# Attention and routing kernel: where GpSimd forms the products, where the expert numbers lie, and the order of a few small steps

## The chip, the cores and the metric

One core of one Trainium2 chip runs one launch. The metric is the device time of that launch in microseconds (us). A run's difference from another is read as a ratio; about 2% is what a single comparison here tells from no change.

## What is computed

The layer has two parts. The first is a cross-attention of a long-convolution kind: for each of 32 heads of 8 channels, the outer product of a context with itself is convolved along 512 positions with the head's kernel and contracted with the normalised input.

```python
kv = einsum('bhil,bhjl->bijhl', k_, v_)              # k = v = ctx (8, 256, 512), head_dim 8
y = irfft(rfft(kv, 1024) * rfft(ssm_kernel, 1024))[..., :512]
out = y + kv * D[None, None, None, :, None]
out = einsum('bijhl,bhil->bjhl', out, q_)            # q = layernorm(x)
x = x + out
```

The second is a mixture of 32 experts over 2048 tokens of 512 channels, four experts a token:

```python
probs = softmax(h @ router_w.T); rw, sel = top_k(probs, 4); rw = rw / sum(rw)
for e in experts:                                    # h = layernorm(x)
    acc += where(sel == e, rw, 0).sum(-1)[:, None] * ((silu(h @ gate_e.T) * (h @ up_e.T)) @ down_e.T)
x = x + acc
```

## The kernel before, in words

The kernel has two stages. In the **attention stage** a loop runs over 16 tiles `i` of 128 tokens; a tile holds two heads (`hp` 0 and 1) of all eight batches. All engines run the same loop, each with its own order of work, and semaphores join them.

- GpSimd, `make_kv(i, hp)`: five multiplications, SBUF to SBUF, form a head's products of context channels: four of 128x256 (L462) and one of 128x128 (L466). They go to a ring of four buffers `kv`; in iteration `i` it makes both heads of tile `i + 1` and then, for tile `i - 3`, copies the token numbers (L474) and issues four indirect DMAs that scatter the rows of `xn2` to their experts' regions (L480).
- TensorE, `conv(i, hp, lo)`: the convolution as triangular products with a Toeplitz matrix (L547), four blocks `lo` into the four banks of `Y`; blocks 0 and 1 are three products, blocks 2 and 3 are seven. `Y` has one copy: block pair `lo // 2` waits until VectorE has read that pair for the head before (`s_prod`). Between them stand the transposes of q (L536), of the attention (L556), of `xn2` (L565), the router's products (L573) and the rank of each token among its expert's tokens (`rank`, L580 and L581, written to `p_rank` in PSUM).
- VectorE, one head: per pair of banks `straight` (L961), `wrapped` (L968) and `opposite` (L974), each a product of `Y` in PSUM with `qT` in SBUF; then `sum_head`, four additions within SBUF (L983, L986, L989, L994). The small steps of the routing stand between the products: the maxima and their indices of the logits, the cast of the indices to floats (`index_to_float`, L1020), `one_hot` (L1025), `mark_chosen` (L1033), and for tile `i - 3` the ranks (`pick_rows` L1040 and L1041, `sum_rows` L1046, `keep_rows` L1052, whose `row_u` GpSimd's scatter waits for). The reciprocals of the standard deviations (L942) stand after the first `straight` of a tile and after the last `opposite`.
- ScalarE: layernorm of the tile two ahead and of the tile behind, copies out of PSUM, and the exponentials of the top four logits (`exp_top`, with a table load each, as the square root has).
- SyncE loads contexts and Toeplitz bands two tiles ahead, once the convolution of the buffer's last user is done.

After a short tail of routing (tables of tiles and experts), the **expert stage** runs the tiles of 128 rows that the scatter filled. Nothing of it is edited.

A semaphore wait stands in an engine's own order: what is behind it on that engine waits too.

Of the kernel before, what the change touches and what calls it, by code (L numbers as in the profile page):

```python
# [79 lines left out]
def build(nc, x, ctx_t, taps, skip_d, router_t, weights, down_rest, out):  # L80
    ctx = ExitStack()
    with ctx:
# [112 lines left out]
        p_count = p_small[:, 2 * E:3 * E]  # L195
        p_tab = p_attn[0:1, 0:4 * P]
# [22 lines left out]
        s_index_f = sem("s_index_f")  # L219
# [197 lines left out]
        def _(pool):  # L417
# [51 lines left out]
            def scatter(i, m):  # L469
# [7 lines left out]
                pool.wait_ge(s_rows, i + 1)  # L477
                hold(pool, s_pool_held)
                for k in range(TOPK):
# [14 lines left out]
            for i in range(NT - 3, NT):  # L494
                scatter(i, i % XN_RING)
# [32 lines left out]
        def _(pe):  # L528
# [47 lines left out]
            def rank(i):  # L576


                pe.wait_ge(s_hot, i + 1)
                nc.tensor.matmul(p_rank, upper[:, :], chosen[:, :], start=True, stop=False)  # L580
# [35 lines left out]
            pe.wait_ge(s_rows, NT)  # L616
# [107 lines left out]
        def _(act):  # L724
# [56 lines left out]
            def exp_top(i):  # L781
# [3 lines left out]
                if is_at_least(i, 1):  # L785
                    act.wait_ge(s_rows, i)
# [26 lines left out]
            def body(i, m):  # L813
# [11 lines left out]
                if is_at_least(i, 1):  # L825
                    deviation2(i - 1)
                    make_xn2(i - 1, (m - 1) % XN_RING)
                if is_at_least(i, 2) and has_next(i):
                    exp_top(i - 2)
# [4 lines left out]
            exp_top(NT - 3)  # L834
# [85 lines left out]
        def _(dve):  # L920
# [57 lines left out]
            def sum_head(i, hp):  # L978
                def slots(first, count):
                    return terms[hp][:, :, first * HD:(first + count) * HD]  # L980

                dve.wait_ge(s_prod, (i * HPT + hp + 1) * NPB)
                v.tensor_tensor(slots(4, 4), slots(0, 4), slots(4, 4), ALU.add).then_inc(s_quarter, 1)  # L983
                dve.wait_ge(s_quarter, i * HPT + hp + 1)
                hold(dve, s_dve_held)
                v.tensor_tensor(slots(4, 2), slots(4, 2), slots(6, 2), ALU.add).then_inc(s_half, 1)  # L986
                dve.wait_ge(s_half, i * HPT + hp + 1)
                hold(dve, s_dve_held)
                v.tensor_tensor(slots(4, 1), slots(4, 1), slots(5, 1), ALU.add).then_inc(s_whole, 1)  # L989
# [4 lines left out]
                v.tensor_tensor(attnT[:, :, hp, :], slots(4, 1), slots(8, 1), ALU.add).then_inc(s_attn, 1)  # L994
# [41 lines left out]
            def pick_rows(i):  # L1036
                dve.wait_ge(s_exp, i + 1)
                v.reciprocal(top_r[:, :], top_sum[:, :]).then_inc(s_top_r, 1)
                dve.wait_ge(s_rank, i + 1)
                v.tensor_tensor(hot_row[:, :, :], hot[:, :, :], p_rank.unsqueeze(1).broadcast_to([P, TOPK, E]), ALU.mult).then_inc(s_hot_row, 1)  # L1040
                v.tensor_tensor(chosen_before[:, :], chosen_before[:, :], chosen[:, :], ALU.add)  # L1041

            def sum_rows(i, m):
# [3 lines left out]
                dve.wait_ge(s_top_r, i + 1)  # L1047
                v.tensor_tensor(xn2[:, m, WEIGHT:WEIGHT + TOPK], top_e[:, :], top_r[:, 0:1].broadcast_to([P, TOPK]), ALU.mult)
# [24 lines left out]
            reciprocal(0, mv1, s_std1, s_ln1)  # L1073
            v.memset(terms[1][:, :, :], 0.0).then_inc(s_terms0, 1)
            dve.wait_ge(s_terms0, HPT)
            dve.wait_ge(s_setup, SETUP)

            def body(i, m):
# [3 lines left out]
                if has_next(i):  # L1082
# [200 lines left out]
```

## Time and profile before

| what | value |
| --- | --- |
| three runs, median (lowest to highest) | 656.92 us (654.33 to 666.63) |
| the profiled execution: time, span | 650.46 us, 648.8 us |
| mean granted TensorE clock in it | 0.943 |
| busy in the span: PE, VectorE, ScalarE, GpSimd | 85%, 75%, 60%, 49% |
| first and last tile of the attention stage begin on VectorE | 14.09 us and 249.09 us |
| first load of the expert stage's rows | 290.63 us |

The shares are means over two stages with different limits, so they don't say what holds the attention stage; for that the tiles are read one by one, from one first `straight` to the next.

### The profile page before, as it was taken

The page shows a single profiled execution, that of the slowest core. Times are in us where ns is not written, and L with a number is a line of the kernel's source. Part 1 is how long each engine was busy: PE and PEld are TensorE (multiplying, and loading weights), DVE is VectorE, ACT ScalarE, POOL GpSimd, SP SyncE. Part 2 cuts the span into 40 slices and gives each one's busy share as a digit, 9 for nine tenths or more (in the row PEclk, how much of TensorE's full clock was granted, in tenths as well). Part 3 has the DMA queues.
Part 4 walks back from the last instruction along what each step waited for, and adds up shares of the span by engine and source line. Part 5 has one row for each costly group of instructions (what it writes and reads, how often), then busy time and mean ns, then how long its engine had stood idle before and what let it go on. Part 6 is the DMA issues. An engine that isn't in the chain of part 4 may idle for free.

```text
span 648.8 us, 15082 instructions
## 1 busy us (share of the span) xinstructions
PE 551.2 (85%) x2882; PEld 464.3 (72%) x2883; DVE 486.6 (75%) x1293; ACT 389.6 (60%) x852; POOL 315.4 (49%) x343
## 2 busy tenths in 40 slices
PE   4898788888888888527999999999999999999980
PEld 2567566666666766416988888888888888888860
DVE  3888989999999899466767887777777777667730
ACT  4356556765656645713767776676767666766640
POOL 6745667776767673430233543342424352434332
PEclk9999899989998999558999999999999999999995
DMA  5557675565556543226789999989989799979665
GB/s 192 171 159 269 239 226 195 193 205 174 205 175 206 190 178 131 115 108 210 223 221 264 271 268 262 226 244 219 260 217 294 186 256 231 266 206 268 112 129 65
DMA packets 55365, 133.50 MB, mean 206 GB/s; under 512 B 6369, under 2 KB 10593, under 8 KB 51233
## 3 DMA queue, kind: packets, MB, share of 16 engines
q1 hardware_dynamic: 26448, 71.84, 32.9%
q0 software_dynamic: 16640, 38.28, 27.1%
q10 hardware_dynamic: 12240, 22.98, 11.6%
q8 instruction: 12, 0.20, 0.1%
q14 instruction: 25, 0.20, 0.1%
HBM read 79.75 MB, written 53.33 MB: 205 GB/s over the span
## 4 chain that ended last, share of the span: by engine, by line
PE 22%; issue 9%; DVE 6%; DMA 6%; ACTq 5%; ACT 4%; DVEq 2%; POOLq 1%; POOL 1%
PE Y L659 11%; PE bank L686 7%; DMA out<-kv,row_now 6%; DVE w_gu L1058 3%; ACT w_gu L796 3%; PE Y L649 2%; ACTq L873 2%; PE bank L679 1%; DVEq L1229 1%; ACT kv L870 1%; POOL out L510 1%; POOLq L503 1%; ACTq L802 1%; DVE hidT L1211 1%; ACTq L890 0%
## 5 line engine op out<-in xcount | busy, mean ns | idle before, releaser
L510 POOL DMA_INDIRECT out<-kv,row_now x80 | 129.9, 1624 | 224.8 <-DMA out<-kv,row_now 128.0
L659 PE MATMUL Y<-w_gu,xtT 128*128 x960 | 188.1, 345 | 2.2 <-DVE w_gu L1058 1.2
L547 PE MATMUL Y<-kv,toep 128*128 128x288 f32 x640 | 174.7, 426 | 3.3 <-DVE terms L974 1.8
L659 PEld LDWEIGHTS Y<-w_gu,xtT 128*128 128x128 f32 x960 | 164.1, 189 | 4.9 <-issue 4.1
L547 PEld LDWEIGHTS Y<-kv,toep 128*128 128x128 f32 x640 | 122.1, 198 | 37.9 <-issue 3.7
L686 PE MATMUL bank<-w_dn,hidT 128*128 x400 | 126.4, 418 | 10.1 <-issue 4.7
L462 POOL TENSOR_TENSOR kv<-ctx_sb 128x256 f32<-128x256 f32 x128 | 97.6, 793 | 28.0 <-DMA ctx_sb<-ctx_t 27.8
L480 POOL DMA_INDIRECT slot_rows<-xn,row_u x64 | 65.8, 1028 | 70.4 <-DVE row_u L1052 52.7
L686 PEld LDWEIGHTS bank<-w_dn,hidT 128*128 128x128 f32 x400 | 66.6, 188 | 22.4 <-issue 17.0
L1058 DVE TENSOR_TENSOR w_gu<-raw,w_gu (+1 forms) x64 | 58.6, 956 | 27.0 <-ACT w_gu L796 26.3
L1207 DVE TENSOR_TENSOR xtT<-Y,xtT 128x512 fp32r<-128x512 f32 x81 | 55.8, 689 | 27.9 <-ACT xtT L856 27.9
L862 ACT ACTIVATE hidT<-bank 128x256 fp32r<-128x256 f32 x80 | 30.1, 377 | 63.1 <-DVE picked L1218 50.9
L796 ACT ACTIVATE w_gu<-raw (+1 forms) x64 | 50.6, 838 | 20.0 <-issue 17.0
L856 ACT ACTIVATE xtT<-Y 128x512 fp32r<-128x512 f32 x81 | 47.8, 591 | 16.4 <-PE Y L649 16.4
L870 ACT ACTIVATE kv<-bank,tile_weight 128x512 f32<-128x512 f32 x80 | 54.6, 682 | 0.2 <-issue 0.2
L649 PE MATMUL Y<-ident,kv 128*128 128x128 f32 x324 | 49.5, 276 | 5.4 <-DMA kv<-slot_rows 5.4
L649 PEld LDWEIGHTS Y<-ident,kv 128*128 128x128 f32 x324 | 40.7, 142 | 16.5 <-issue 5.4
L961 DVE TENSOR_TENSOR terms<-Y,qT 128x512 f32<-128x512 f32 x64 | 43.5, 679 | 8.6 <-PE Y L547 8.0
L738 ACT ACTIVATE mv<-mv 128x1 f32<-128x1 f32 x32 | 9.4, 294 | 65.0 <-DVE mv L942 65.0
L536 PE MATMUL bank<-ident,xn 128*128 128x128 f32 x64 | 12.4, 324 | 40.3 <-ACT xn L741 40.3
L1211 DVE TENSOR_TENSOR hidT<-bank,hidT 128x256 fp32r<-128x256 f32 x80 | 33.6, 421 | 15.0 <-ACT hidT L862 14.9
L983 DVE TENSOR_TENSOR terms<-terms 128x1024 f32<-128x1024 f32 x32 | 41.6, 1301 | 0.1
(136 smaller groups left out, 751.4 us busy)
## 6 DMA issues: line engine op xcount, KB each, us to landing
raw<-weights SPq DMA_DIRECT2D x32, 1024.0 KB, 5.8
kv<-slot_rows ACTq DMA_DIRECT2D x85, 264.0 KB, 6.0
toep<-taps_d SPq DMA_DIRECT2D x32, 256.0 KB, 3.7
slot_rows<-pad_rows SPq DMA_DIRECT2D x8, 792.0 KB, 5.3
ctx_sb<-ctx_t SPq DMA_DIRECT2D x32, 192.0 KB, 2.7
out<-xr SPq DMA_DIRECT2D x16, 256.0 KB, 5.2
raw<-down_rest SPq DMA_DIRECT2D x32, 128.0 KB, 6.4
slot_rows<-pad_rows SPq DMA_DIRECT2D x6, 528.0 KB, 5.0
```

Of the source, the lines that this page charges most:

```text
L462: g.tensor_tensor(kv[n][:, c, 0:HALF * HC].rearrange("p (d b i) -> p d b i", d=HALF, b=B), base, shifted, ALU.mult)
L480: g.indirect_dma_start(out=slot_rows[:, :], out_offset=bass.IndirectOffsetOnAxis(ap=row_u[m][:, k:k + 1], axis=0), in_=xn2[:, m, :], in_of ...
L510: g.indirect_dma_start(out=out[:, :], out_offset=bass.IndirectOffsetOnAxis(ap=row_now[u][:, 0:1], axis=0), in_=yt[u][:, :], in_offset=None ...
L547: mm = nc.tensor.matmul(Y[:, lo, 0:NPAIR], toep[par * HPT + hp][:, (lo - m) * P:(lo - m + 1) * P], kv[par * HPT + hp][:, m, :], start=(m = ...
L649: mm = nc.tensor.transpose(bank[u % 2][:, c * P:(c + 1) * P], xt[u][:, c * P:(c + 1) * P], ident[:, :])
L659: return nc.tensor.matmul(o, xtT[u % 2][x_part][:, c * P:(c + 1) * P], w_gu[w_part][:, bass.ds(slot, 1), c * GU:(c + 1) * GU].rearrange("p ...
L686: return nc.tensor.matmul(bank[6 + u % 2][:, :], hidT[u % 2][h_part][:, c * P:(c + 1) * P], w_dn[w_part][:, bass.ds(slot, 1), c * L:(c + 1 ...
L796: nc.scalar.activation(one(w_gu[HI], slot)[:, half], one(raw, e % RING)[:, half], ACT.Copy).then_inc(s_gu_hi, 1)
L856: nc.scalar.activation(xtT[u % 2][HI][:, :], bank[u % 2][:, :], ACT.Copy).then_inc(s_xt_hi, 1)
L870: nc.scalar.activation(yt[u][:, :], bank[6 + u % 2][:, :], ACT.Copy, scale=tile_weight[:, bass.ds(t, 1)]).then_inc(s_yt, 1)
L1058: ins = v.tensor_tensor(one(w_gu[LO], slot)[:, half], one(raw, e % RING)[:, half], one(w_gu[HI], slot)[:, half].bitcast(F32), ALU.subtract)
L1207: v.tensor_tensor(xtT[u % 2][LO][:, :], bank[u % 2][:, :], xtT[u % 2][HI][:, :].bitcast(F32), ALU.subtract).then_inc(s_xt_lo, 1)
```

## The change

Five edits, all in the attention stage and its tail.

1. GpSimd's `make_kv(i, hp)` also waits for `s_attn >= (i - 1) * 2 + hp`, from tile 1's second head on: the first head of tile `i + 1` waits until VectorE has summed the second head of tile `i - 1`, the second until it has summed the first head of tile `i`. The scatter is parted: token copy, waits and two DMAs between the two heads' products, two DMAs behind the second.
2. The expert numbers are copied once into PSUM (`p_iota`), and `one_hot` reads them there.
3. On TensorE `rank(i - 3)` stands behind all four blocks of the first head instead of between blocks 1 and 2. `chosen_before` gets a semaphore of its own and is added to behind `keep_rows`.
4. The reciprocal for `xn1` moves from behind the next tile's first `straight` to the end of the tile; before the loop tile 1's reciprocal is taken ahead of the second `terms` memset. The reciprocal and the product that make the routing weights move from `pick_rows` and `sum_rows` into the sums of the tile before (`invert_sum`, `scale_weights`), with `s_weights`.
5. On ScalarE `exp_top(i - 2)` stands ahead of `make_xn2(i - 1)` in every tile, the last one too, where it stood behind the loop.

```diff
             def make_kv(i, hp, par):
                 n = par * HPT + hp
+                if is_at_least(i, 2) or (i, hp) == (1, 1):
+                    pool.wait_ge(s_attn, (i - 1) * HPT + hp)
                 pool.wait_ge(s_ctx[n], (i - par) * (16 // 2) + 16)
...
                 if has_next(i):
                     make_kv(i + 1, 0, 1 - par)
+                if is_at_least(i, 3):
+                    fill_row(i - 3, (m - 3) % XN_RING)
+                    scatter((m - 3) % XN_RING, range(TOPK // 2))
+                if has_next(i):
                     make_kv(i + 1, 1, 1 - par)
                 if is_at_least(i, 3):
-                    scatter(i - 3, (m - 3) % XN_RING)
+                    scatter((m - 3) % XN_RING, range(TOPK // 2, TOPK))
...
-                conv(i, 0, 0, par)
-                conv(i, 0, 1, par)
+                for lo in range(NL):
+                    conv(i, 0, lo, par)
                 if is_at_least(i, 3):
                     rank(i - 3)
-                conv(i, 0, 2, par)
-                conv(i, 0, 3, par)
...
                     deviation2(i - 1)
+                if is_at_least(i, 2):
+                    exp_top(i - 2)
+                if is_at_least(i, 1):
                     make_xn2(i - 1, (m - 1) % XN_RING)
-                if is_at_least(i, 2) and has_next(i):
-                    exp_top(i - 2)
...
-                v.tensor_tensor(hot[:, :, :], expert_iota[:, :].unsqueeze(1).broadcast_to([P, TOPK, E]),
+                v.tensor_tensor(hot[:, :, :], p_iota.unsqueeze(1).broadcast_to([P, TOPK, E]),
...
             reciprocal(0, mv1, s_std1, s_ln1)
+            dve.wait_ge(s_xn1, 1)
+            reciprocal(1, mv1, s_std1, s_ln1)
             v.memset(terms[1][:, :, :], 0.0).then_inc(s_terms0, 1)
             dve.wait_ge(s_terms0, HPT)
             dve.wait_ge(s_setup, SETUP)
+            v.tensor_copy(p_iota, expert_iota[:, :]).then_inc(s_iota, 1)
+            dve.wait_ge(s_iota, 1)
...
                 straight(i, par, 0, 0)
-                if has_next(i):
-                    reciprocal(i + 1, mv1, s_std1, s_ln1)
                 wrapped(par, 0, 0)
...
                     keep_rows(i - 3, (m - 3) % XN_RING)
-                sum_head(i, 0)
+                    add_chosen(i - 3)
+                quarter(i, 0)
+                half(i, 0)
+                whole(i, 0)
+                finish(i, 0)
...
-                sum_head(i, 1)
+                if not isinstance(i, int) or i < NT - 2:
+                    reciprocal(i + 2, mv1, s_std1, s_ln1)
+                quarter(i, 1)
+                half(i, 1)
+                if before2:
+                    invert_sum(i - 2)
+                whole(i, 1)
+                if before2:
+                    scale_weights(i - 2, (m - 2) % XN_RING)
+                finish(i, 1)
```

## Rows read from the trace of the kernel before

**Rows 1.** Windows by tile: length, then busy us (count) by engine, PEclk, DMA share.

```profile
58.46:75.64 17.18, 13.02 (x68) 10.20 (x66) 16.22 (x36) 10.17 (x22) 13.62 (x20) 1.00 0.77 265
...
108.54:123.70 15.16, 12.67 (x65) 10.21 (x64) 14.00 (x36) 10.17 (x22) 11.62 (x16) 1.00 0.57 191
...
138.87:156.47 17.60, 14.68 (x64) 11.33 (x64) 16.26 (x37) 10.17 (x22) 12.85 (x18) 0.90 0.54 178
...
235.25:249.09 13.84, 11.65 (x59) 9.47 (x60) 12.87 (x36) 8.22 (x16) 6.04 (x9) 1.00 0.26 102
```

**Rows 2.** Groups of VectorE: count, busy us, mean ns, idle before.

```profile
L986 DVE TENSOR_TENSOR terms<-terms 128x512 f32<-128x512 f32 x32 | 29.4, 920 | 4.8 <-DVE terms L983 0.9
L994 DVE TENSOR_TENSOR attnT<-terms 128x256 f32<-128x256 f32 x32 | 16.9, 527 | 7.6 <-PE bank L556 3.9 <-DVE terms L989 0.2
...
L1025 DVE TENSOR_TENSOR hot<-expert_iota,xn 128x128 f32<-128x128 f32 x16 | 10.6, 660 | 0.3
...
L1020 DVE CAST xn<-top_i 128x4 f32<-128x4 uint32 x16 | 5.5, 343 | 0.3
```

**Rows 3.** Single lines on VectorE: shortest, median and longest ns.

```profile
L961 DVE TENSOR_TENSOR terms<-Y,qT x64: 671/677/693, 14.1 to 258.0; 128x512 f32<-128x512 f32 x64
...
L986 DVE TENSOR_TENSOR terms<-terms x32: 691/693/3029, 20.7 to 261.0; 128x512 f32<-128x512 f32 x32
...
L994 DVE TENSOR_TENSOR attnT<-terms x32: 424/427/860, 22.3 to 262.4; 128x256 f32<-128x256 f32 x32
...
L1025 DVE TENSOR_TENSOR hot<-expert_iota,xn x16: 291/305/2369, 52.0 to 276.1; 128x128 f32<-128x128 f32 x16
...
L1020 DVE CAST xn<-top_i x16: 159/168/2200, 51.7 to 275.7; 128x4 f32<-128x4 uint32 x16
```

**Rows 4.** Timeline of VectorE in tile 14, which has no products beside it.

```profile
235.25 0.68 DVE L961 TENSOR_TENSOR terms<-Y,qT 128x512 f32<-128x512 f32 x1
...
236.64 0.26 DVE L1040 TENSOR_TENSOR hot_row<-hot,bank 128x128 f32<-128x128 f32 x1
...
238.46 0.15 DVE L1052 CAST row_u<-row_f 128x4 uint32<-128x4 f32 x1
...
241.33 0.42 DVE L994 TENSOR_TENSOR attnT<-terms 128x256 f32<-128x256 f32 x1
...
242.38 0.67 DVE L961 TENSOR_TENSOR terms<-Y,qT 128x512 f32<-128x512 f32 x1
...
243.60 0.16 DVE L1020 CAST xn<-top_i 128x4 f32<-128x4 uint32 x1
...
245.99 1.22 DVE L983 TENSOR_TENSOR terms<-terms 128x1024 f32<-128x1024 f32 x1
```

**Rows 5.** Timeline of VectorE and GpSimd side by side, in three tiles.

```profile
85.04 2.36 POOL L462 TENSOR_TENSOR kv<-ctx_sb 128x256 f32<-128x256 f32 x4
85.23 2.20 DVE L1020 CAST xn<-top_i 128x4 f32<-128x4 uint32 x1
...
119.48 1.33 DVE L983 TENSOR_TENSOR terms<-terms 128x1024 f32<-128x1024 f32 x1
...
239.51 1.17 POOL L480 DMA_INDIRECT slot_rows<-xn,row_u  x1 [2.59 <-DVE row_u L1052]
...
240.98 1.07 POOL L480 DMA_INDIRECT slot_rows<-xn,row_u  x1 [0.30 <-issue]
```

**Rows 6.** Timeline of VectorE at the start.

```profile
7.14 1.98 DVE L1074 MEMSET terms<- 128x2304 f32 x1 [0.43 <-issue]
...
16.52 0.17 DVE L942 RECIPROCAL mv<-mv 128x1 f32<-128x1 f32 x1 [1.73 <-ACT mv L735]
```

**Rows 7.** Timeline of TensorE in tile 14: rank, then blocks 2 and 3.

```profile
245.76 0.39 PE L581 MATMUL bank<-chosen_before,ones 128*128 128x32 f32 x2
...
246.00 3.66 PE L547 MATMUL Y<-kv,toep 128*128 128x288 f32 x14
```

**Rows 8.** Timeline of ScalarE in the last tile.

```profile
261.36 1.28 ACT L788 ACT_TABLE_LOAD   x1
```

More of the change, by code:

```diff
@@ L195, in build @@
         p_count = p_small[:, 2 * E:3 * E]
+        p_iota = p_small[:, 3 * E:4 * E]
         p_tab = p_attn[0:1, 0:4 * P]
@@ L477, in scatter @@
                 pool.wait_ge(s_rows, i + 1)
+                pool.wait_ge(s_weights, i + 1)
                 hold(pool, s_pool_held)
-                for k in range(TOPK):
+            def scatter(m, copies):
+                for k in copies:
                     g.indirect_dma_start(out=slot_rows[:, :],
@@ L494, in _ @@
             for i in range(NT - 3, NT):
-                scatter(i, i % XN_RING)
+                fill_row(i, i % XN_RING)
+                scatter(i % XN_RING, range(TOPK))
             def add_rows(t, u):
@@ L976, in opposite, with slots, quarter, half @@
                                 q_part(par, hp, pair, HALF, [[HALF, 2], [QB, 2 * B], [1, HALF]]), ALU.mult).then_inc(s_prod, 1)
-            def sum_head(i, hp):
-                def slots(first, count):
-                    return terms[hp][:, :, first * HD:(first + count) * HD]
+            def slots(hp, first, count):
+                return terms[hp][:, :, first * HD:(first + count) * HD]
+            def quarter(i, hp):
                 dve.wait_ge(s_prod, (i * HPT + hp + 1) * NPB)
-                v.tensor_tensor(slots(4, 4), slots(0, 4), slots(4, 4), ALU.add).then_inc(s_quarter, 1)
+                v.tensor_tensor(slots(hp, 4, 4), slots(hp, 0, 4), slots(hp, 4, 4), ALU.add).then_inc(s_quarter, 1)
+            def half(i, hp):
                 dve.wait_ge(s_quarter, i * HPT + hp + 1)
                 hold(dve, s_dve_held)
-                v.tensor_tensor(slots(4, 2), slots(4, 2), slots(6, 2), ALU.add).then_inc(s_half, 1)
+                v.tensor_tensor(slots(hp, 4, 2), slots(hp, 4, 2), slots(hp, 6, 2), ALU.add).then_inc(s_half, 1)
+            def whole(i, hp):
                 dve.wait_ge(s_half, i * HPT + hp + 1)
                 hold(dve, s_dve_held)
-                v.tensor_tensor(slots(4, 1), slots(4, 1), slots(5, 1), ALU.add).then_inc(s_whole, 1)
+                v.tensor_tensor(slots(hp, 4, 1), slots(hp, 4, 1), slots(hp, 5, 1), ALU.add).then_inc(s_whole, 1)
+            def finish(i, hp):
                 if is_at_least(i, 1):
@@ L1033, in mark_chosen, with invert_sum, scale_weights, pick_rows @@
                 v.tensor_reduce(chosen[:, :], hot[:, :, :].rearrange("p k e -> p e k"), AX.X, ALU.add).then_inc(s_hot, 1)
-            def pick_rows(i):
+            def invert_sum(i):
                 dve.wait_ge(s_exp, i + 1)
                 v.reciprocal(top_r[:, :], top_sum[:, :]).then_inc(s_top_r, 1)
+            def scale_weights(i, m):
+                dve.wait_ge(s_top_r, i + 1)
+                if is_at_least(i, XN_RING):
+                    dve.wait_ge(s_scatter[m], scattered(i, m))
+                hold(dve, s_dve_held)
+                v.tensor_tensor(xn2[:, m, WEIGHT:WEIGHT + TOPK], top_e[:, :], top_r[:, 0:1].broadcast_to([P, TOPK]), ALU.mult).then_inc(s_weights, 1)
+            def pick_rows(i):
                 dve.wait_ge(s_rank, i + 1)
                 v.tensor_tensor(hot_row[:, :, :], hot[:, :, :], p_rank.unsqueeze(1).broadcast_to([P, TOPK, E]), ALU.mult).then_inc(s_hot_row, 1)
-                v.tensor_tensor(chosen_before[:, :], chosen_before[:, :], chosen[:, :], ALU.add)
-            def sum_rows(i, m):
+            def add_chosen(i):
+                v.tensor_tensor(chosen_before[:, :], chosen_before[:, :], chosen[:, :], ALU.add).then_inc(s_chosen_before, 1)
+            def sum_rows(i):
                 dve.wait_ge(s_hot_row, i + 1)
@@ L1119, in _ @@
             pick_rows(NT - 3)
-            sum_rows(NT - 3, (NT - 3) % XN_RING)
+            sum_rows(NT - 3)
+            add_chosen(NT - 3)
             keep_rows(NT - 3, (NT - 3) % XN_RING)
@@ L1129, in _ @@
                     reciprocal(NT - 1, mv2, s_std2, s_ln2)
+                invert_sum(i)
                 pick_rows(i)
-                sum_rows(i, m)
+                scale_weights(i, m)
+                sum_rows(i)
+                add_chosen(i)
                 keep_rows(i, m)
```

18 lines of the change are left out of this document (9 added, 9 removed).

## Prediction

> **What bounds the kernel now.** I first read the windows by tile, cut from one tile's first `straight` to the next [rows 1]. Between 58.46 and 235.25 us eleven tiles (3 to 13) take 176.8 us, 16.07 each; but six of them take 15.2 to 15.4 us, one 15.9 and four 17.2 to 17.7 (one or two of each kind stand there). Tile 14, which has all of VectorE's work and no products of GpSimd, takes 13.84. In that tile VectorE is busy 12.87 of 13.84 us, TensorE 11.65, ScalarE 8.22, GpSimd 6.04: VectorE's own order sets the length, the rest being the short gaps between dependent additions.
>
> Second, the groups of VectorE against the shortest of each line [rows 2, 3]. Four operations that work within SBUF take longer than they need: L986 32 x (920 - 691) = 7.3 us, L994 32 x (527 - 424) = 3.3, L1025 16 x (660 - 291) = 5.9, L1020 16 x (343 - 159) = 2.9; 19.4 us together. L961, which reads PSUM and SBUF, spreads from 671 to 693 ns whatever GpSimd does. Third, the timeline of both engines [rows 5]: a cast of 0.16 us that began 0.19 us after a run of GpSimd's four large products took 2.20 us and ended with the run, at 87.4; an addition of 1.22 us [rows 4] took 1.33 and came in between two of the products. So the attention stage is bound by VectorE, and what VectorE loses is lost to GpSimd's products at operations within SBUF.
>
> **Edit 1 and 2, the products and the expert numbers.** All steady times below count from a tile's first `straight`, by tile 14 [rows 4]: `hot_row` is due at 1.39, `row_u` at 3.21, the first head's last addition from 6.08 to 6.50, the second head's `straight` at 7.13, the cast at 8.35, the second head's first addition at 10.74, the next tile at 13.84.
>
> The first head's products now start when the last addition of the tile before ends, about 0.1 to 0.3 with the semaphore. Four large ones take 2.36 [rows 5], the small one about 0.45, an estimate from its share of the elements: done at about 3.1, just when the first additions are due. Their excess is gone but for 0 to 0.2 us a tile. Behind them GpSimd waits for `row_u`; before, the first DMA came 0.90 after `row_u` had ended and the second ended 2.54 later [rows 4, 5], so at 6.80. Queued behind the new wait is the second head's run: it starts at 6.8, not at 6.5 when the addition ends, and its large products end at 9.16. TensorE, which needs them, gets to the second head's next convolution half a tile later, so this wait costs it nothing; if GpSimd were 5 us late it would cost the difference.
>
> In 6.80 to 9.16 VectorE reads PSUM, with two exceptions. `one_hot` now has one operand in PSUM; `hot_row`, of the same size and with the same kind of operands, takes 0.26 us [rows 4], so its 5.9 us of excess goes. The cast L1020 stays: SBUF to SBUF, due at 8.35, inside the run. By the cast of 85.23 it waits for the run's end, 9.16, and is done at 9.19 in place of 8.51: 0.68 us. The bounds are 0 (the run ends earlier) and 2.04 (2.20 - 0.16, a run that begins just ahead of it). I take 0.65, since the row shows this very instruction.
>
> The Trainium skill, SBUF — State Buffer, § Who interferes with whom, says that VectorE and GpSimd share a pair of ports as an exclusive lock held for one whole instruction, and that a cast can be among the operations that take it. The addition at 119.48 agrees; the cast that sat out four products does not. By the rule the cast would wait for one product at most; that is the second rival.
>
> **Edit 3, rank.** `rank` takes no less time, but it starts behind blocks 2 and 3 of the first head, which may start when the tile before has read its last bank, some 3.1 us before its end (its last additions begin at 10.74 of 13.84). They take 3.66 us and rank about 0.5 [rows 7]: done at about 1.1, where `hot_row` waits for it at 1.39 less the two reciprocals that leave. Cover 0.2 us; price of its loss, the lateness itself, because `straight` of the second pair stands behind `hot_row`. In exchange blocks 2 and 3 start some 0.4 earlier; they don't bind (TensorE is busy 11.65 of 13.84) [rows 1]. Zero, with 0 to 0.6 a tile for the range.
>
> **Edit 4, reciprocals and weights.** The same count of instructions. Two of them fall into the idle gaps between the additions; a gain of about 0.1 a tile, which I set against the 0 to 0.2 above. The xn1 reciprocal a third of a tile earlier lets q come earlier; TensorE's waits for it are hidden in tile 14, so zero.
>
> At the start it costs. `reciprocal(1)` now stands ahead of the second memset, and it had to wait until 16.52 for ScalarE's deviation of tile 1 [rows 6]. Behind it on VectorE: the memset (0.43 idle and 1.98, so 19.10), the copy to PSUM with its own wait (0.3 to 0.4, between the small casts and the products of this size), and only then the first `straight`, at about 19.5 in place of 14.09; TensorE waits for that in turn, since `Y` has one copy. The first `straight` had waited before for the same reciprocal right behind itself, so the loss at the next product is about 3.4 (16.6 to 20.1). What is given back: tiles 0 to 2 took 44.4 us. A bare head is 2.65 us of products (3.21 less small steps, estimate) and 3.10 of additions (10.74 to 13.84): tile 0 some 11.6, tile 1 with the addition of x 12.3, tile 2 with the maxima and a delayed cast 13.6. Tile 3 then starts at 57.0 in place of 58.46: a gain of 1.5, with -1.5 (TensorE at 1.2 GHz there) to +2.5 as bounds.
>
> **Edit 5, exponentials.** Inside the loop ScalarE waited for a reciprocal where it now does them: 10.2 of 15.2 us busy in a full tile [rows 1], zero. In the last tile they now come ahead of the last-but-one `xn2`: a table load of 1.28 [rows 8] and three small steps, some 1.8 us, of which TensorE's wait for the last attention hides 0.6. Cost 1.2; bounds 0 and 2.
>
> **The sum.** A steady tile becomes 13.84 + 0.65 = 14.5; eleven take 159.5 in place of 176.8: 17.3 saved. First tiles 1.5 saved, tile 14 about 0.1, tail 1.2 lost; the expert stage is only shifted. Saved 17.7: the profiled 650.46 us becomes 632.8. The three runs' median is 656.92, 1.0% above that execution; by the same factor the forecast is **639 us**.
>
> **Rivals.** (a) The cast waits for one product or escapes: half a product's time, about 0.3, or nothing, so 14.1 or 13.84 a tile, 4 to 7 us better: 632 to 635. For it: the 1.33 us addition. Against: the cast's own row.
> (b) TensorE or the run's start slips: `hot_row` waits for a late rank, or the first head's products overrun into the additions, 0.4 to 0.8 us a tile: 11 x 0.6 = 6.6 us worse, 646. For: covers of 0.2 us at both places. Against: TensorE is idle for 2.5 of 15.16 us in the tile of 108.54, at a granted clock of 1.00 [rows 1], so it has room for the lateness.
> (c) The change doesn't separate the engines at all, because waits and DMAs move a run onto the additions again: 16 us a tile as now, no gain, and start and tail cost 2 to 3: 657 to 660. Against: the places above.
> (d) Slower: the second run begins late enough that the cast meets its head. Then it loses 2 us in every tile, TensorE starves behind it, and the clock falls to its lower level for part of the tile, as in 138.87 to 156.47, 17.60 us at a mean of 0.90 [rows 1]. It decides when the run begins within some 0.3 us before 8.35, that is if GpSimd's first two copies end 1.4 us later than I have them. Then 11 x 17.5 = 192.5, 15.7 lost, less 0.3 net at the ends: 666, or 672 against the median.
>
> **How the numbers follow.** Forecast 0.48; (a) 0.18; (b) 0.18; (c) 0.08; (d) 0.06; 0.02 for what I don't see. Two in ten may be left out: the upper part of (b), (c) and (d), and the far end of (a); with the start's and tail's bounds that gives 629 to 651. Two per cent, about what a measurement of this kernel tells from no change, is 643.8: the forecast mostly, (a) and a little of (b) lie below, 0.65; the rest of (b), the poorer end of the forecast and (c) between, 0.27; above 670 lie (d) and what I don't see, 0.08.
>
> **What would show it.** Steady tiles of 14.3 to 14.7 with L986, L994, L1025 at their shortest and L1020 near 0.8 us; `hot_row` without idle time; the first `straight` at 19 to 20 us; GpSimd's second run starting 6.5 to 7 us into a tile; the last attention transposes a microsecond behind the additions. The forecast is wrong if the cast stays at 0.16 or reaches 2, if additions still meet products, or if VectorE idles on TensorE by more than 0.3 us a tile.

## The result and the profile after

| | before | changed |
| --- | --- | --- |
| median of 4 runs (lowest to highest) | 659.62 us (654.33 to 666.63) | 636.42 us (634.04 to 637.7) |
| ratio, 95% interval | | 0.967 [0.9587, 0.9753] |
| the profiled execution: time, span | 650.46, 648.8 us | 637.06, 635.3 us |
| first `straight`; start of tile 3, 14, 15 | 14.09; 58.46, 235.25, 249.09 | 20.02; 58.72, 220.75, 235.28 |
| mean of tiles 3 to 13 | 16.07 us | 14.73 us |
| expert stage, from its first load to the end | 358.2 us | 358.3 us |

The forecast of 639 us lies 2.6 above the median, and the steady tile of 14.5 us lies 0.2 below the one measured. The two profiled executions differ by 13.4 us, the medians by 23.2, where the forecast saved 17.7 in the profile. The profile of before is among that kernel's shortest executions (nineteen runs of it, beside the experiments, went from 652 to 686 us), so the comparison below goes by the attention stage in the profiles. The expert stage, which nothing edits, took 358 to 369 us in the profiles and 385 in one, and totals carry that along.

The windows by tile, cut at the first `straight` as in [rows 1] (length, then busy us and count by engine, granted clock, DMA share, GB/s), show tiles 3, 7, 8, 10 and 14 of the changed kernel:

```profile
58.72:73.32 14.60, 12.80 (x66) 9.98 (x65) 13.89 (x36) 10.07 (x22) 9.86 (x15) 1.00 0.75 217
117.20:131.85 14.65, 12.76 (x59) 9.96 (x58) 13.94 (x36) 10.10 (x22) 9.95 (x15) 0.88 0.63 213
131.85:147.44 15.59, 14.19 (x71) 11.03 (x71) 13.90 (x37) 10.06 (x22) 9.93 (x15) 1.00 0.55 179
162.42:176.94 14.52, 12.67 (x64) 9.72 (x63) 13.81 (x36) 10.06 (x22) 9.95 (x15) 1.00 0.58 202
220.75:235.28 14.53, 12.81 (x66) 9.99 (x65) 13.83 (x36) 7.24 (x15) 10.80 (x16) 1.00 0.28 111
```

The tiles of 17.2 to 17.7 us are gone; one of 15.59 is left. VectorE is busy for 13.8 to 13.9 us in all of them. In the groups of VectorE (count, busy us, mean ns, idle before), against [rows 2]:

```profile
L1000 DVE TENSOR_TENSOR terms<-terms 128x512 f32<-128x512 f32 x32 | 22.1, 692 | 4.7 <-DVE terms L995 0.9
L1038 DVE CAST xn<-top_i 128x4 f32<-128x4 uint32 x16 | 16.4, 1027 | 0.3
L1012 DVE TENSOR_TENSOR attnT<-terms 128x256 f32<-128x256 f32 x32 | 13.6, 426 | 3.4 <-issue 0.2 <-DVE terms L1005 0.2
L1043 DVE TENSOR_TENSOR hot<-bank,xn 128x128 f32<-128x128 f32 x16 | 4.7, 292 | 0.3
```

Additions and `one_hot` run at their shortest (920 to 692 ns, 527 to 426, 660 to 292). The cast went the other way, from 343 ns to 1027: 16.4 us in all, against some 2.6 at 160 ns each. The timeline of both engines in tile 10 shows why (start, duration, engine, line):

```profile
168.27 0.42 DVE L1012 TENSOR_TENSOR attnT<-terms 128x256 f32<-128x256 f32 x1
...
169.01 2.36 POOL L466 TENSOR_TENSOR kv<-ctx_sb 128x256 f32<-128x256 f32 x4
...
170.54 1.27 DVE L1038 CAST xn<-top_i 128x4 f32<-128x4 uint32 x1
...
171.32 0.45 POOL L470 TENSOR_TENSOR kv<-ctx_sb 128x128 f32<-128x128 f32 x1
...
171.72 0.28 DVE L986 TENSOR_TENSOR terms<-Y,qT 128x128 f32<-128x128 f32 x1
```

The second head's run starts 6.59 us into the tile. The cast starts 1.53 into the run and ends at 171.81, not with the four large products (171.37) but with the small one (171.77), and `opposite`, which TensorE needs for the next convolution, stands behind it. At the start the timeline of VectorE, against [rows 6]:

```profile
17.19 0.17 DVE L954 RECIPROCAL mv<-mv 128x1 f32<-128x1 f32 x1 [10.41 <-ACT mv L747]
17.78 1.98 DVE L1103 MEMSET terms<- 128x2304 f32 x1 [0.43 <-issue]
19.79 0.20 DVE L1106 COPY bank<-expert_iota 128x32 f32<-128x32 f32 x1
20.02 0.69 DVE L973 TENSOR_TENSOR terms<-Y,qT 128x512 f32<-128x512 f32 x1
```

The memset and the copy stand behind the reciprocal that ScalarE held up, as drawn in the forecast, 0.5 us later. The wait list of TensorE (what it waited for, us in total, times, longest) is the other view that matters, first of before:

```profile
PE bank L536 <- ACT xn L741: 40.3, 16, 8.2
```

and of the changed kernel, where L548 is the same transpose of q:

```profile
PE Y L559 <- DVE terms L986: 25.0, 16, 2.1
PE bank L548 <- ACT xn L753: 8.8, 2, 8.3
```

Without the one long wait at the start, before waits 32.1 us in 15 tiles for `xn1`, 2.1 a tile; the changed kernel 0.5 in all. It waits instead for `opposite`, up to 2.1 us.

### The profile page after: what moved, and what is told of

It reads as the page before. It is cut to its first block, busy times and chain, and to the rows that moved or that the text cites. A ratio compares the mean times of both kernels' runs of the same rounds, so it can differ in the third digit from the quotient of the medians.

```text
span 635.3 us, 15144 instructions
## 1 busy us (share of the span) xinstructions
PE 546.2 (86%) x2882; PEld 458.6 (72%) x2883; DVE 475.4 (75%) x1294; ACT 388.2 (61%) x852; POOL 292.0 (46%) x343
## 4 chain that ended last, share of the span: by engine, by line
PE 21%; DMA 10%; issue 9%; DVE 5%; ACTq 4%; ACT 4%; DVEq 2%; POOLq 2%; POOL 1%
PE Y L671 10%; DMA out<-kv,row_now 10%; PE bank L698 7%; DVE w_gu L1085 2%; ACT w_gu L808 2%; PE Y L661 2%; ACTq L885 2%; PE bank L691 1%; POOLq L515 1%; POOL out L522 1%; DVEq L1275 1%; ACT kv L882 1%; DMA kv<-slot_rows 0%; ACTq L814 0%; DVE hidT L1257 0%
## 5 line engine op out<-in xcount | busy, mean ns | idle before, releaser
L559 PEld LDWEIGHTS Y<-kv,toep 128*128 128x128 f32 x640 | 120.2, 195 | 70.1 <-DVE terms L986 23.8
L466 POOL TENSOR_TENSOR kv<-ctx_sb 128x256 f32<-128x256 f32 x128 | 75.4, 622 | 65.4 <-DVE attnT L1012 59.8
L487 POOL DMA_INDIRECT slot_rows<-xn,row_u x64 | 67.3, 1052 | 42.5 <-issue 17.0
L698 PEld LDWEIGHTS bank<-w_dn,hidT 128*128 128x128 f32 x400 | 66.6, 188 | 23.0 <-issue 17.3
L661 PEld LDWEIGHTS Y<-ident,kv 128*128 128x128 f32 x324 | 40.7, 142 | 16.9 <-issue 5.6
L742 ACT ACTIVATE junk<-xr 128x512 f32<-128x512 f32 (+1 forms) x32 | 20.3, 634 | 34.0 <-DVE xr L1017 26.9
L1279 DVE TENSOR_TENSOR hid<-gate,Y 128x192 f32<-128x192 f32 x80 | 28.1, 351 | 16.3 <-ACT gate L907 9.8
L995 DVE TENSOR_TENSOR terms<-terms 128x1024 f32<-128x1024 f32 x32 | 39.2, 1224 | 0.1
```

The source lines that it names most:

```text
L466: g.tensor_tensor(kv[n][:, c, 0:HALF * HC].rearrange("p (d b i) -> p d b i", d=HALF, b=B), base, shifted, ALU.mult)
L487: g.indirect_dma_start(out=slot_rows[:, :], out_offset=bass.IndirectOffsetOnAxis(ap=row_u[m][:, k:k + 1], axis=0), in_=xn2[:, m, :], in_of ...
L559: mm = nc.tensor.matmul(Y[:, lo, 0:NPAIR], toep[par * HPT + hp][:, (lo - m) * P:(lo - m + 1) * P], kv[par * HPT + hp][:, m, :], start=(m = ...
L661: mm = nc.tensor.transpose(bank[u % 2][:, c * P:(c + 1) * P], xt[u][:, c * P:(c + 1) * P], ident[:, :])
L698: return nc.tensor.matmul(bank[6 + u % 2][:, :], hidT[u % 2][h_part][:, c * P:(c + 1) * P], w_dn[w_part][:, bass.ds(slot, 1), c * L:(c + 1 ...
```

## Experiments

Places of the profiles of all kernels (us; the mean is that of tiles 3 to 13):

| kernel | first `straight` | tile 3 | mean tile | tile 15 |
| --- | --- | --- | --- | --- |
| before | 14.09 | 58.46 | 16.07 | 249.09 |
| before + parted scatter | 14.06 | 59.20 | 15.61 | 245.38 |
| before + edit 3 | 13.99 | 60.04 | 15.91 | 248.93 |
| before + `xn1` reciprocal early (of edit 4) | 14.13 | 58.44 | 14.95 | 236.57 |
| before + edits 1, 2 | 14.11 | 55.36 | 15.23 | 237.95 |
| before + edits 3 to 5 | 19.03 | 59.80 | 14.83 | 236.35 |
| changed | 20.02 | 58.72 | 14.73 | 235.28 |
| changed, `one_hot` from SBUF | 19.77 | 58.57 | 14.73 | 235.14 |
| changed, without GpSimd's wait | 19.27 | 58.86 | 14.90 | 236.90 |
| changed, start parted | 14.35 | 58.10 | 14.70 | 234.34 |
| changed, cast late | 19.34 | 57.69 | 13.67 | 221.85 |
| both of these | 14.00 | 58.30 | 13.65 | 222.34 |
| cast late, start as before | 14.01 | 54.28 | 13.69 | 218.74 |
| the same without GpSimd's wait | 14.18 | 57.35 | 16.22 | 250.61 |

### The wait alone: changed kernel without it

```diff
             def make_kv(i, hp, par):
                 n = par * HPT + hp
-                if is_at_least(i, 2) or (i, hp) == (1, 1):
-                    pool.wait_ge(s_attn, (i - 1) * HPT + hp)
```

> The changed kernel without GpSimd's wait for s_attn; all else of the change stays, the parted scatter and the expert numbers in PSUM too. Theory (the gain comes from keeping the products out of VectorE's additions): products meet additions and casts again, steady tiles of 15.2 to 17.5 us, L995 to L1012 above their shortest again, 12 to 20 us slower than the changed kernel, ratio to the kernel before 0.985 to 1.005. Rival (the gain comes from the order of the small steps, rank, reciprocals and exponentials): steady tiles stay at 14.5 to 14.8 and the ratio at 0.965 to 0.975.

Measured: 642.93 us, 0.9803 [0.9687, 0.9919] of before. The theory that this wait is worth 12 to 20 us falls: ten of the eleven tiles take 14.75 to 14.86 and one 16.18, a mean of 14.90 for 14.73. (The median is 6.5 us above the changed kernel's; in the profiles 1.6 us of the difference lie ahead of tile 15 and 5.8 in the expert stage, 364.1 for 358.3.) The timeline of a tile, GpSimd's two runs and what they meet:

```profile
155.46 2.35 POOL L464 TENSOR_TENSOR kv<-ctx_sb 128x256 f32<-128x256 f32 x4
...
156.97 0.87 DVE L1036 CAST xn<-top_i 128x4 f32<-128x4 uint32 x1
157.78 0.45 POOL L468 TENSOR_TENSOR kv<-ctx_sb 128x128 f32<-128x128 f32 x1
...
160.70 3.49 POOL L464 TENSOR_TENSOR kv<-ctx_sb 128x256 f32<-128x256 f32 x4
161.23 0.88 DVE L998 TENSOR_TENSOR terms<-terms 128x512 f32<-128x512 f32 x1
162.26 0.62 DVE L1003 TENSOR_TENSOR terms<-terms 128x256 f32<-128x256 f32 x1
```

The second head's run starts 6.60 us into its tile without the wait too: it stands behind the two DMAs of the parted scatter, and those wait for `row_u`. The other run lies on additions again, but they come in between its products and lose 0.2 us each, while the products stretch from 2.36 to 3.49. In the tile of 16.18 an addition begins 0.10 us behind the head of the run instead, and takes 2.96 us for 0.42. The cast ends with the four large products here and loses less, 0.7 us.

### Products and numbers alone: before with edits 1 and 2

```diff
+                if is_at_least(i, 2) or (i, hp) == (1, 1):
+                    pool.wait_ge(s_attn, (i - 1) * HPT + hp)
...
-                v.tensor_tensor(hot[:, :, :], expert_iota[:, :].unsqueeze(1)...
+                v.tensor_tensor(hot[:, :, :], p_iota.unsqueeze(1)...
```

> The kernel before with edits 1 and 2 alone: GpSimd's waits, the parted scatter, the expert numbers in PSUM; rank, reciprocals, weights and exponentials as before. Theory: steady tiles of 14.5 to 15.0 us, and a first straight at 14 to 15 us since the memset is not moved, so 3 to 6 us are won at the start: ratio 0.955 to 0.970. Rival (order of the small steps): steady tiles above 15.2 and a ratio of 0.985 to 1.0.

Measured: 644.95 us, 0.9784 [0.9673, 0.9895]. Tiles 3 to 13 take 14.9 to 15.6 us, 15.23 in the mean: the tile is that of the rival, just, and the ratio lies between the two. Groups of VectorE:

```profile
L996 DVE TENSOR_TENSOR terms<-terms 128x512 f32<-128x512 f32 x32 | 22.1, 692 | 5.2 <-DVE terms L993 1.5
L1030 DVE CAST xn<-top_i 128x4 f32<-128x4 uint32 x16 | 16.2, 1010 | 0.3
L1051 DVE TENSOR_TENSOR chosen_before<-chosen_before,chosen 128x32 f32<-128x32 f32 x16 | 6.6, 415 | 0.0
```

The additions are clean, the cast pays as in the changed kernel, and the addition to `chosen_before`, ahead of its place in edit 3, meets the first run (415 ns, 192 in the changed kernel). The long tiles are gone, though TensorE still waits 25.1 us in all for `xn1`, 16.9 of it behind the start (32.1 in before); its clock is 1.00 in every tile. So edits 1 and 2 by themselves carry 11.1 us at tile 15: 3.1 in the first three tiles, 9.3 in tiles 3 to 13, less 1.3 in tile 14. The 9.3 come from the tiles that had been long: before's shorter ones took 15.2 too.

### Numbers in PSUM: changed kernel with `one_hot` from SBUF

```diff
-                v.tensor_tensor(hot[:, :, :], p_iota.unsqueeze(1)...
+                v.tensor_tensor(hot[:, :, :], expert_iota[:, :].unsqueeze(1)...
```

> The changed kernel with one_hot reading the expert numbers in SBUF, as before (the copy to PSUM stays, unread). Theory: the cast ahead of it already sits out the whole run of products, so one_hot finds GpSimd done and stays near 0.29 us; steady tiles 14.5 to 14.8, ratio 0.960 to 0.972. Rival (the expert numbers in PSUM carry part of the gain): one_hot waits 0.4 to 2 us in each tile, 5 to 25 us slower than the changed kernel, ratio 0.975 to 1.005.

Measured: 637.66 us, 0.9741 [0.9649, 0.9834]; the mean tile is 14.73, the same as with them in PSUM. While the cast ahead sits out the run, `one_hot` comes after it and has nothing to meet. Edit 2 is worth nothing here.

### The cast moved out of the run

```diff
-                if before2:
-                    index_to_float(i - 2, (m - 2) % XN_RING)
                 opposite(par, 1, 0)
-                if before2:
-                    one_hot(i - 2, (m - 2) % XN_RING)
                 straight(i, par, 1, 1)
-                if before2:
-                    mark_chosen(i - 2)
                 wrapped(par, 1, 1)
+                if before2:
+                    index_to_float(i - 2, (m - 2) % XN_RING)
                 opposite(par, 1, 1)
+                if before2:
+                    one_hot(i - 2, (m - 2) % XN_RING)
...
+                if before2:
+                    mark_chosen(i - 2)
```

> The changed kernel with the cast of the expert indices moved behind the second head's last wrapped product, one_hot behind the last opposite and mark_chosen behind the reciprocals, so that the cast comes after the run of products. Theory (the cast's stall of 1.05 us a tile is on the path): cast 0.16 to 0.25 us, steady tiles 13.5 to 13.9, 10 to 14 us faster than the changed kernel, ratio 0.942 to 0.955. Rival (TensorE, 12.8 us busy of 14.6, takes over at once): cast short, but VectorE idles on TensorE's banks and a tile stays at 14.3 or more, ratio 0.960 to 0.970.

Measured: 624.88 us, 0.9594 [0.945, 0.9737]. The tile falls from 14.73 to 13.67 us and the cast's group to 169 ns. `one_hot` and `mark_chosen` move along with it, but `one_hot` was at its shortest already. So the cast's place cost 1.06 us a tile in the mean, 0.09 of it through the one tile of 15.59, which goes too. Nothing takes its place: TensorE has room for tiles of 13.7.

### The start parted

```diff
             reciprocal(0, mv1, s_std1, s_ln1)
-            dve.wait_ge(s_xn1, 1)
-            reciprocal(1, mv1, s_std1, s_ln1)
             v.memset(terms[1][:, :, :], 0.0).then_inc(s_terms0, 1)
...
+                if isinstance(i, int) and i == 0:
+                    dve.wait_ge(s_xn1, 1)
+                    reciprocal(1, mv1, s_std1, s_ln1)
                 quarter(i, 0)
                 half(i, 0)
```

> The changed kernel with tile 1's reciprocal behind the first head's last opposite, in place of ahead of the second memset. Theory (the moved memset is a cost of its own at the start): first straight at 14 to 15 us in place of 20.0, tile 3 at 53.5 to 55.0 in place of 58.7, steady tiles unchanged at 14.5 to 14.8; 3.5 to 5 us faster than the changed kernel in the attention stage, ratio 0.955 to 0.965. Rival (the start is held by x's arrival and TensorE's transposes anyway): first straight earlier, but tile 3 not before 57.5.

Measured: 637.18 us, 0.9696 [0.9607, 0.9786]. The first `straight` moves from 20.02 to 14.35, yet tile 0 becomes 17.89 us long and tile 3 gains 0.6. The timeline of VectorE, ScalarE and TensorE:

```profile
18.92 0.15 DVE L954 RECIPROCAL mv<-mv 128x1 f32<-128x1 f32 x1
...
19.63 0.81 ACT L753 ACTIVATE xn<-xr,mv 128x512 f32<-128x512 f32 x1
...
20.50 0.80 PE L548 MATMUL bank<-ident,xn 128*128 128x128 f32 x4 [2.88 <-ACT xn L753]
```

The transpose of q for tile 1 stands ahead of the second head's convolution on TensorE, and it waits for this reciprocal, which comes here at 18.92, behind the last product of the first head. (Behind the first `straight`, as in before, it is tried further down.) The same with the cast late, in one kernel:

> The late cast and the earlier start together, all else as changed. If both costs are their own: tile 3 at 52.5 to 54, steady tiles 13.5 to 13.9, the last tile starting at 216 to 218 us, 15 to 18 us faster than the changed kernel, ratio 0.935 to 0.950. Rival (one cost hides the other, or TensorE takes over): less than 12 us.

Measured: 633.84 us, without a ratio; tile 3 at 58.30 and 13.65 a tile, so the start gives nothing here.

### The order alone: before with edits 3, 4 and 5

The changed kernel loses edits 1 and 2: the wait, the parted scatter and the numbers in PSUM.

```diff
-                if is_at_least(i, 2) or (i, hp) == (1, 1):
-                    pool.wait_ge(s_attn, (i - 1) * HPT + hp)
...
-                if is_at_least(i, 3):
-                    fill_row(i - 3, (m - 3) % XN_RING)
-                    scatter((m - 3) % XN_RING, range(TOPK // 2))
...
                 if is_at_least(i, 3):
-                    scatter((m - 3) % XN_RING, range(TOPK // 2, TOPK))
+                    fill_row(i - 3, (m - 3) % XN_RING)
+                    scatter((m - 3) % XN_RING, range(TOPK))
...
-                v.tensor_tensor(hot[:, :, :], p_iota.unsqueeze(1)...
+                v.tensor_tensor(hot[:, :, :], expert_iota[:, :].unsqueeze(1)...
```

> Edits 3 to 5 alone: rank, reciprocals, weights and exponentials as changed; no wait for s_attn, the scatter in one piece, the expert numbers in SBUF. Theory as it stands now (the second head's run must be put at the reading part; the parted scatter does most of that): products meet the additions as in the kernel before, steady tiles 15.0 to 17.5 us, mean 15.5 to 16.2, ratio 0.985 to 1.005. Rival (the order of the steps carries it): tiles of 14.6 to 15.0 and a ratio of 0.970 to 0.980.

Measured: 638.74 us, 0.9705 [0.9615, 0.9794]: as good as the whole change in all but 1.1 us at tile 15. No tile is over 15.1. The timeline of tile 7, which took 14.48:

```profile
128.01 0.16 DVE L1034 CAST xn<-top_i 128x4 f32<-128x4 uint32 x1
...
128.31 0.29 DVE L1039 TENSOR_TENSOR hot<-expert_iota,xn 128x128 f32<-128x128 f32 x1
...
129.03 3.88 POOL L464 TENSOR_TENSOR kv<-ctx_sb 128x256 f32<-128x256 f32 x4
...
131.56 0.88 DVE L996 TENSOR_TENSOR terms<-terms 128x512 f32<-128x512 f32 x1
132.58 1.03 DVE L1001 TENSOR_TENSOR terms<-terms 128x256 f32<-128x256 f32 x1
```

Products still lie on additions, at a price of 0.2 and 0.6 us here, and cast and `one_hot` are through 0.4 us before the run begins. The theory that order without separation gives tiles of 15.5 to 16.2 falls, and with it the account on which the forecast stood. What is left is which part does it, and three kernels take before with one part each: the parted scatter of edit 1, edit 3, and one reciprocal of edit 4.

### The parted scatter alone, and edit 3 alone

```diff
                     make_kv(i + 1, 0, 1 - par)
+                if is_at_least(i, 3):
+                    fill_row(i - 3, (m - 3) % XN_RING)
+                    scatter((m - 3) % XN_RING, range(TOPK // 2))
+                if has_next(i):
                     make_kv(i + 1, 1, 1 - par)
                 if is_at_least(i, 3):
-                    scatter(i - 3, (m - 3) % XN_RING)
+                    scatter((m - 3) % XN_RING, range(TOPK // 2, TOPK))
```

> The kernel before with the scatter parted (token copy and two DMAs between the two heads' products, two behind them) and nothing else: no wait for s_attn, expert numbers in SBUF, old order. Without the wait the changed kernel kept tiles of 14.77, so if it is the parted scatter that places the products: steady tiles 14.8 to 15.4 and a ratio of 0.975 to 0.985. If the wait and the parted scatter can each do it only with the new order: tiles of 15.5 to 17, ratio 0.99 to 1.005.

Measured: 658.23 us, 0.9967 [0.9879, 1.0056], mean tile 15.61: three long tiles (16.66, 17.31, 17.28), the rest near 15.05.

```diff
-                conv(i, 0, 0, par)
-                conv(i, 0, 1, par)
+                for lo in range(NL):
+                    conv(i, 0, lo, par)
                 if is_at_least(i, 3):
                     rank(i - 3)
-                conv(i, 0, 2, par)
-                conv(i, 0, 3, par)
...
                     keep_rows(i - 3, (m - 3) % XN_RING)
+                    add_chosen(i - 3)
```

> The kernel before with edit 3 alone: rank behind four blocks, the addition to chosen_before behind keep_rows. Theory (q's lateness makes the long tiles): nothing changes, tiles of 15.2 with three or four of 17 and more, mean 15.8 to 16.2. Rival (rank's place between the blocks is what starves TensorE): TensorE's waits for chosen go, long tiles go, mean 15.0 to 15.4.

Measured: 660.68 us, 0.9972 [0.9897, 1.0047], mean tile 15.91, four tiles of 17.1 to 17.4. In its wait list:

```profile
PE bank L536 <- ACT xn L741: 33.7, 15, 8.1
```

and in its windows by tile, a long one and a short one:

```profile
92.58:110.00 17.42, 14.55 (x66) 11.19 (x66) 16.00 (x37) 10.17 (x22) 11.73 (x16) 0.90 0.59 213
110.00:125.09 15.09, 12.92 (x68) 10.19 (x67) 13.87 (x36) 10.17 (x22) 10.50 (x14) 1.00 0.56 191
```

Neither part removes the long tiles. With edit 3 alone all four are there, each at a mean clock of 0.90. With the parted scatter three are left: tile 3, at 1.00, and two at 0.80 and 0.90, in which the last addition of the first head waits 1.26 and 0.85 us for TensorE's transposes, meets a run and takes 2.27 and 2.68 us for 0.43.

### One reciprocal earlier

```diff
                 straight(i, par, 0, 0)
-                if has_next(i):
-                    reciprocal(i + 1, mv1, s_std1, s_ln1)
+                if isinstance(i, int) and i == 0:
+                    reciprocal(1, mv1, s_std1, s_ln1)
                 wrapped(par, 0, 0)
...
                     reciprocal(i - 1, mv2, s_std2, s_ln2)
+                if not isinstance(i, int) or i < NT - 2:
+                    reciprocal(i + 2, mv1, s_std1, s_ln1)
                 sum_head(i, 1)
```

> The kernel before with one move alone: the reciprocal for xn1 at the end of the tile before (tile 1's behind the first straight, as it was). Theory of the long tiles: TensorE waits 2.3 to 2.6 us for xn1, its clock falls to 1.2 GHz for 3.4 us, the transposes of the attention come late, VectorE's last addition waits 0.4 to 1.3 us for them, and then one_hot or the cast meets the head of GpSimd's run and sits out 2 us. With q early: no wait of TensorE on xn1, clock 1.00 in all steady tiles, none over 16 us after tile 3, mean 15.0 to 15.4 in place of 16.07, 8 to 12 us faster than the kernel before in the attention stage. Rival (the long tiles come from GpSimd's place alone): tiles of 17 us stay, mean 15.8 to 16.2.

Measured: tile 15 starts at 236.57 in place of 249.09: 12.5 us from one instruction a tile, 8.1 of it in tiles 4, 8 and 10 and 1.4 in tile 3. The total does not show it: the median is 670.18 us, and none of the four executions (662.47 to 678.14) is short. In the profile the unedited expert stage took 385.0 us (358.2 before). There is no ratio for it, and why that stage was so long stays open, so the gain is shown for the attention stage alone. The wait list and two windows:

```profile
PE bank L536 <- ACT xn L741: 13.0, 13, 8.2
```

```profile
104.46:119.06 14.60, 12.91 (x64) 10.08 (x64) 13.75 (x37) 10.36 (x23) 11.19 (x15) 1.00 0.61 207
133.72:148.40 14.68, 13.11 (x65) 10.08 (x64) 13.82 (x37) 10.07 (x23) 11.71 (x16) 1.00 0.63 205
```

TensorE waits 4.8 us for `xn1` behind the start, not 32.1; no tile is long (the longest is tile 3, 15.75), and the clock is 1.00 in every steady one. The mean tile, 14.95, leaves 0.12 to edit 3, edit 5 and the weights of edit 4 (14.83 with all of them); the last two were not run by themselves.

### Cast late with the old start, with the wait and without

```diff
             reciprocal(0, mv1, s_std1, s_ln1)
-            dve.wait_ge(s_xn1, 1)
-            reciprocal(1, mv1, s_std1, s_ln1)
...
                 straight(i, par, 0, 0)
+                if isinstance(i, int) and i == 0:
+                    reciprocal(1, mv1, s_std1, s_ln1)
                 wrapped(par, 0, 0)
```

> The late cast, and tile 1's reciprocal back behind the first straight as in the kernel before. The start cost is real if tile 3 begins at 54 to 56 us (edits 1 and 2 on the old start: 55.4) with steady tiles of 13.5 to 13.9 and the last tile at 217.5 to 219.5 us, some 3 us ahead of the late cast alone and 30 ahead of the kernel before; ratio 0.940 to 0.955. Rival (the start is as long either way): tile 3 at 57.5 or later.

Measured: 623.11 us, 0.9462 [0.9341, 0.9583] of before, the shortest median of all kernels here. Tile 3 starts at 54.28, 3.4 us ahead of the late cast with the new start: that is what the new start costs. A window and the timeline of the second run:

```profile
109.06:122.69 13.63, 12.49 (x63) 9.75 (x62) 12.88 (x36) 9.99 (x22) 10.60 (x15) 1.00 0.71 229
```

```profile
101.76 2.35 POOL L466 TENSOR_TENSOR kv<-ctx_sb 128x256 f32<-128x256 f32 x4
...
104.08 0.45 POOL L470 TENSOR_TENSOR kv<-ctx_sb 128x128 f32<-128x128 f32 x1
104.54 0.17 DVE L1038 CAST xn<-top_i 128x4 f32<-128x4 uint32 x1
```

The cast now begins 0.01 us behind the run. The same kernel without GpSimd's wait:

```diff
-                if is_at_least(i, 2) or (i, hp) == (1, 1):
-                    pool.wait_ge(s_attn, (i - 1) * HPT + hp)
```

> The kernel of the run ahead without the wait for s_attn. If the wait earns its place only once the cast is out of its run: the first head's products start on GpSimd some 2 us early and meet three additions and the weights' product, 0.8 us a tile: steady tiles 14.2 to 14.6, 6 to 10 us slower than the run ahead. Rival (the wait is worth next to nothing, as in the first experiment): within 2 us, tiles below 13.9.

Measured: 660.78 us, 0.9933 [0.9854, 1.0012]: back to before. A tile is 16.22 us, far over the 14.2 to 14.6 expected. Timeline and windows:

```profile
133.86 2.36 POOL L464 TENSOR_TENSOR kv<-ctx_sb 128x256 f32<-128x256 f32 x4
133.98 2.93 DVE L1003 TENSOR_TENSOR terms<-terms 128x256 f32<-128x256 f32 x1
```

```profile
121.33:137.39 16.06, 12.84 (x64) 10.10 (x64) 15.31 (x37) 10.06 (x22) 10.83 (x15) 1.00 0.59 192
185.41:203.64 18.23, 16.27 (x56) 12.45 (x57) 13.49 (x37) 9.58 (x21) 9.93 (x15) 0.72 0.42 149
```

An addition of 0.43 us that starts 0.12 after the head of a run sits out all five products, 2.5 us. So the wait that was worth 0.17 us a tile in the changed kernel is worth 2.5 here (31.9 us at tile 15).

## Why the prediction came out as it did

**What held.** The forecast's marks for the separation are all there: second run at 6.59 us (6.5 to 7), additions and `one_hot` at their shortest, first `straight` at 20.02 (19 to 20). The choice of the cast as what stays in the run was right: moved out, the tile is 13.67, and that is the bare tile, near the 13.84 it was counted from.

**The step that failed** is in edit 4: "TensorE's waits for it are hidden in tile 14, so zero". It was read in the one tile without GpSimd's products. In before, TensorE waited 2.1 us a tile for `xn1`, and tile 8 of that kernel shows what it turns into. Its timeline, of TensorE, VectorE and GpSimd:

```profile
141.05 1.11 PE L536 MATMUL bank<-ident,xn 128*128 128x128 f32 x4 [2.48 <-ACT xn L741]
...
145.44 0.43 DVE L994 TENSOR_TENSOR attnT<-terms 128x256 f32<-128x256 f32 x1 [0.62 <-PE bank L556]
...
147.71 0.54 DVE L1020 CAST xn<-top_i 128x4 f32<-128x4 uint32 x1
148.24 2.36 POOL L462 TENSOR_TENSOR kv<-ctx_sb 128x256 f32<-128x256 f32 x4
148.39 2.37 DVE L1025 TENSOR_TENSOR hot<-expert_iota,xn 128x128 f32<-128x128 f32 x1
```

and the window behind that wait:

```profile
141.05:144.46 3.41, 3.41 (x10) 2.69 (x11) 3.12 (x9) 2.57 (x7) 1.15 (x1) 0.50 0.06 19
```

TensorE idles for 2.48 us, its granted clock is 0.50 (1.2 GHz) for the next 3.41, its attention transposes come late, the last addition waits 0.62 for them, VectorE's small steps slip by about that much, and `one_hot` lands 0.15 behind the head of a run and sits it out, 2.1 us. Tile 10 goes the same way (clock 0.61 from 174.24 to 178.60, a wait of 0.60, `one_hot` 2.37), and so does tile 4 (a wait of 1.26, the cast 2.20). The run begins 9.4 us into each of these tiles, as in the short ones; `one_hot` begins there at 8.66 to 8.83, in tiles 8 and 10 at 9.52 and 9.56. The forecast put all four tiles of 17.2 to 17.7 down to the products alone, and that holds for tile 3. It has a clock of 1.00 and its small steps in time, but two additions meet the runs, the second at the head of one:

```profile
71.54 3.03 DVE L986 TENSOR_TENSOR terms<-terms 128x512 f32<-128x512 f32 x1
71.67 2.34 POOL L462 TENSOR_TENSOR kv<-ctx_sb 128x256 f32<-128x256 f32 x4
```

Take the idle time away (one reciprocal) and the run still begins 9.3 to 9.4 us into a tile, but the long tiles go. That the clock fell because of the idle time isn't tried by itself: in the early-reciprocal kernel the idle time, the low clock and the long tiles leave together. Nor does each such wait end in a long tile. The wait for `xn1` was 1.8 us or more in all eleven, and the clock fell in four; the fourth, tile 12, met no head and took 15.87.

So the saving is not where the forecast put it. Edits 1 and 2 alone give 11.1 us at tile 15, edits 3 to 5 alone 12.7, together 13.8: for the most part they are two ways of removing the same long tiles. On top of the order, the separation of the products, credited with nearly all 17.3, gave 0.10 us a tile, because the cast inside the second run (1.06) takes back what the additions no longer lose. Its worth shows only where the cast has left: 2.5 us a tile.

**Terms of the sum, by the profile.** Tiles 3 to 13 saved 14.75 us (176.8 to 162.0), forecast 17.3. The cast cost 1.06 us a tile for 0.65 (1.27 us long, where the forecast's mark was near 0.8), since it sat out the small product too; against a bare tile of 13.67 for 13.84 that leaves the 0.2 us. Why it ends with the large products in one kernel and with the small one in another stays open. The first tiles gained nothing (tile 3 0.26 later; forecast 1.5 earlier): reciprocal 1 came at 17.19, not 16.52, and tile 0 took 12.83 for 11.6, with the clock at 0.50 from 22.00 to 25.42. Its bounds had held that. Tile 14 lost 0.7 (14.53 for about 13.75): before had no products in it because GpSimd had made them a tile early, and the new wait puts them back beside the cast. The tail lost 0.2 us between the start of tile 15 and the tables (31.05 for 30.84), not 1.2: the transposes of `xn2` at 248.65 come ahead of the attention's at 249.56. So the profile saved -0.3 + 14.75 - 0.7 - 0.2, less 0.1 in the expert stage and 0.1 outside the span: 13.4, for 17.7. That the total still came so near is luck: the profile was forecast 4.3 us too short, and the factor from profile to median, 1.0099, added 6.2 us that weren't there, as the changed kernel's profiled 637.06 lies just above its median.

**The rivals.** (a), the cast escapes, did not happen; what it would give, and more, was had by moving the cast. It is the one that the forecast calls the second rival. By the Trainium skill, SBUF — State Buffer, § Who interferes with whom, the shared ports are held for one instruction and the order of issue decides who blocks. The additions in the order-alone kernel, which come in between single products, agree; the cast that waits for product after product, `one_hot` in before (2.37 us) and the addition of 2.93 us do not, so here the measurement decides. (b) showed in one tile of eleven: in the tile of 15.59 `hot_row` waited 0.98 us for a rank behind convolutions that had run at the lower clock, 0.50 from 127.82 to 131.23. That fall followed a wait of TensorE, 1.89 us, for the `opposite` behind the cast. (c) and (d) did not happen, though (d) has the right mechanism in the wrong kernel: a small step meeting the head of a run makes three of the four long tiles of before, and an addition meeting it those of the last experiment.

## What to carry to other kernels

After moving one engine's work off another's, list what still stands inside the run, the smallest steps too: a cast of 0.16 us took back nearly the whole gain, and moving it past three products, with the two steps that follow from it, gave 13.4 us. The worth of a wait depends on the order around it (0.17 or 2.5 us a tile for the same one), so try it again after each change of order. An idle wait of the engine that isn't the bound may come back as late results, here behind a lower clock, and then as a collision elsewhere: look in the long tiles for the first wait that the short tiles lack or have smaller, not for the operation that is longest.

## What was not expected of the hardware

In these rows a VectorE operation within SBUF either came in after one of GpSimd's back-to-back products or sat out all that were left of the run. The small ones that began 0.10 to 0.19 us behind the head of a run lost it whole (128x4, 128x128, 128x256: 2.0 to 2.5 us), and so did one of 128x512 that began 0.13 ahead of it (2.3 us). One of 128x1024 that began 0.15 behind, in the kernel with edit 3 alone, lost 0.3. Most additions of 128x256 to 128x1024 that began in the middle lost 0.1 to 0.6, and there the four products stretched from 2.36 us to 3.5 and 3.9. What decides between the two was not tried by itself.
